# A mixture-of-experts stage that keeps each unit's output in device memory and gathers it by token, instead of turning it back on TensorE

## The diff under test

The results of all units but the last two are copied by VectorE from bank 2 to `y_out` (`keep`) and stored into the unit's own rows of `slots`; in the last unit GpSimd gathers, for each token, its two rows (a row of zeros where the unit is one of the last two) and VectorE adds them to x (`add_met`). Only the last two units use `scatter`, `back`, `y_hi` and `y_lo`. The shared expert's output in banks 4 to 7 is added to x at the start of unit 0, which frees these banks: the turned hidden chunks get a bank each (3, 4, 5) and the turned rows bank 6. The two low parts of down weights that GpSimd made in each unit (`wd_lo`, chunks 0 and 1) are made by VectorE; the orders of ScalarE, VectorE, TensorE and of the queue in a unit are changed with that. The clearing of `slots` moves from the value stage into the score stage, one transfer after each four tiles of the stream, and the four first loads of the value ring are spread over the stream.

```diff
-        slots = nc.dram_tensor("slots", (NU * P, ROW), F32, kind="Internal").ap()
+        slots = nc.dram_tensor("slots", (NU * P + 1, ROW), F32, kind="Internal").ap()
 
         ps = scope.enter_context(nc.psum_tensor("ps", [P, 8, 512], F32))
+
+        def turned_hidden(c, last):
+            return ps[:, 3 if last else 3 + c, 0:2 * P]
...
 
                         sp.wait_ge(att_ready, g * U + (s - U + 1 + SB))
...
-
-            refill1(1, CT // U // 2)
+                    sp.dma_start(slots[bass.ds(g * P - P, P), :].rearrange("p (h c) -> p h c", h=2),
+                                 blank[:, :].unsqueeze(1).to_broadcast([P, 2, ROW // 2])).then_inc(cleared, 16)
+
+            assert NU == CT // U - 1
+            sp.wait_ge(blank_ready, 1)
+            sp.dma_start(slots[NU * P:NU * P + 1, :].rearrange("p (h c) -> p h c", h=2),
+                         blank[0:1, :].unsqueeze(1).to_broadcast([1, 2, ROW // 2])).then_inc(cleared, 16)
+            refill1(1, 8)
             for s in range(R2):
                 sp.dma_start(ring2[:, s, :, :], ctx_in[s]).then_inc(ring2_full[s], 16)
-            refill1(CT // U // 2, CT // U)
+                refill1(8 + 2 * s, 10 + 2 * s)
...
-            sp.wait_ge(blank_ready, 1)
-            for u in range(NU):
-                sp.dma_start(slots[u * P:(u + 1) * P, :].rearrange("p (h c) -> p h c", h=2),
-                             blank[:, :].unsqueeze(1).to_broadcast([P, 2, ROW // 2])).then_inc(cleared, 16)
...
-            def load_unit(u, expert_, first=False):
+            def load_unit(u, expert_, first=False, store=True):
                 for c in range(CH):
                     if not first:
                         sp.wait_ge(up_lo_ready, u * CH + (c + 1 - CH))
                     sp.dma_start(raw_u[c][:, :, :], up_in[expert_ * 2 + c] if c < 2 else up_last_in[expert_]).then_inc(up_full[c], 16)
-                if not first:
-                    load_rows(u)
+                    if not first and c == 0:
+                        load_rows(u)
+                if store:
+                    sp.wait_ge(y_ready, u - 1)
+                    sp.dma_start(slots[bass.ds((u - 2) * P, P), 0:D], y_out[:, :]).then_inc(y_stored, 16)
                 for c in range(CH):
                     if not first:
                         if c < 2:
...
                     sp.dma_start(raw_d[c][:, :, :], down_in[expert_ * CH + c]).then_inc(dn_full[c], 16)
...
             for c in range(2):
                 sp.wait_ge(rows_out[c], 16 * ST)
             load_rows(0, first=True)
-            with sp.Fori(1, E) as e:
+            load_unit(1, 1, store=False)
+            with sp.Fori(2, E) as e:
...
-                sp.wait_ge(added, st + 1)
+                sp.wait_ge(added, 3 * ST + st + 1)
...
-            def down_low(u, c):
-                pool.wait_ge(dn_hi_ready, u * CH + (c + 1))
-                pool.tensor_tensor(wd_lo[c][:, :, :], raw_d[c][:, :, :], wd_hi[c][:, :, :].bitcast(F32),
-                                   ALU.subtract).then_inc(dn_lo_ready, 1)
-
-            for c in range(2):
-                pool.wait_ge(down_done, 9 + c + CREDIT)
-                down_low(0, c)
+            def gather_kept(c):
+                for st in range(ST):
+                    pool.indirect_dma_start(met[:, c, st, :], None, slots,
+                                            bass.IndirectOffsetOnAxis(kept_of[:, c, st:st + 1], 0)).then_inc(met_full[c], 16)
+
             pool.wait_ge(more_ready, 1)
             final = pool.value_load(more[0:1, 0:1], min_val=0, max_val=MORE) + (E - 1)
-            with pool.Fori(1, final + 1) as e:
-                for c in range(2):
-                    down_low(e, c)
+            pool.wait_ge(y_stored, (final - 1) * 16)
+            pool.tensor_tensor(blank[:, 0:1], blank[:, 0:1], blank[:, 1:2], ALU.add)
+            gather_kept(0)
+            gather_kept(1)
...
             def output_high(u):
+
...
+            def gathered_high(u, bank=6):
                 act.wait_ge(turned_psum, u + 1)
...
             def unit(u, first=False, last=False):
                 silu_e(u, 0)
+                down_high(u, 1)
                 if not last:
                     up_high(u + 1, 0)
+                else:
+                    output_high(u - 1)
                 if not first:
-                    output_high(u - 1)
+                    act.wait_ge(y_psum_e, u * CH)
                 down_high(u, 2)
                 silu_e(u, 1)
-                hidden_high(u, 0)
-                if not last:
-                    up_high(u + 1, 1)
+                hidden_high(u, 0, last)
                 silu_e(u, 2)
-                hidden_high(u, 1)
+                hidden_high(u, 1, last)
                 if not last:
                     gathered_high(u + 1)
+                    hidden_high(u, 2)
+                    up_high(u + 1, 1)
                     up_high(u + 1, 2)
-                hidden_high(u, 2)
-                if not last:
                     act.wait_ge(y_psum_e, u * CH + 1)
                     down_high(u + 1, 0)
-                    act.wait_ge(y_psum_e, u * CH + 2)
-                    down_high(u + 1, 1)
                 else:
+                    hidden_high(u, 2, last)
                     output_high(u)
 
             for n, i in enumerate(DOWN):
...
                 if n == SH - 2:
                     act.wait_ge(down_lo_ready, 10)
...
-            down_high(0, 1)
...
-            def turn_hidden(u, c):
+            def turn_hidden(u, c, last=False):
                 pe.wait_ge(prod_e_done, u * CH + (c + 1))
                 for t in range(2):
-                    mm = pe.transpose(ps[:, 3, t * P:(t + 1) * P], hid_e[:, c, t * P:(t + 1) * P], ident[:, :])
+                    mm = pe.transpose(turned_hidden(c, last)[:, t * P:(t + 1) * P], hid_e[:, c, t * P:(t + 1) * P],
...
-            def turn_gathered(u):
+            def turn_gathered(u, bank=6):
                 pe.wait_ge(xg_full, u * 16 + 16)
                 for k in range(KC):
-                    mm = pe.transpose(ps[:, 1, k * P:(k + 1) * P], xgn[:, k * P:(k + 1) * P], ident[:, :])
+                    mm = pe.transpose(ps[:, bank, k * P:(k + 1) * P], xgn[:, k * P:(k + 1) * P], ident[:, :])
                 mm.then_inc(turned_psum, 1)
 
-            def scatter(u, last=False):
-                pe.wait_ge(back_ready, u + 1)
-                pe.wait_ge(y_lo_ready, u + 1)
+            def scatter(n):
+
+                pe.wait_ge(back_ready, n + 1)
+                pe.wait_ge(y_lo_ready, n + 1)
                 for st in range(ST):
                     for part in (y_hi, y_lo):
-                        mm = pe.matmul(ps[:, 4 + st, :], back[:, st * P:(st + 1) * P], part[:, :], start=False,
-                                       stop=(last and part is y_lo), skip_group_check=True)
-                    if last:
+                        mm = pe.matmul(ps[:, 4 + st, :], back[:, st * P:(st + 1) * P], part[:, :],
+                                       start=(n == 0 and part is y_hi), stop=(n == 1 and part is y_lo),
+                                       skip_group_check=True)
+                    if n == 1:
                         mm.then_inc(out_psum, 1)
-                if not last:
+                if n == 0:
                     mm.then_inc(scattered, 1)
 
             def unit(u, first=False, last=False):
...
                 up(u, 0)
                 if not first:
                     down(u - 1, 2)
-                up(u, 1)
-                turn_hidden(u, 0)
-                if not first:
-                    scatter(u - 1)
-                up(u, 2)
-                pe.wait_ge(hl_ready, u * CH + 1)
-                turn_hidden(u, 1)
+                if first:
+                    pe.wait_ge(added, ST)
                 if not last:
                     turn_gathered(u + 1)
+                up(u, 1)
+                turn_hidden(u, 0, last)
+                if last:
+                    scatter(0)
+                up(u, 2)
+                if last:
+                    pe.wait_ge(hl_ready, u * CH + 1)
+                turn_hidden(u, 1, last)
+                if not first and not last:
+                    pe.wait_ge(y_ready, u)
                 down(u, 0)
-                pe.wait_ge(hl_ready, u * CH + 2)
-                turn_hidden(u, 2)
+                if last:
+                    pe.wait_ge(hl_ready, u * CH + 2)
+                turn_hidden(u, 2, last)
                 down(u, 1)
                 if last:
                     down(u, 2)
-                    scatter(u, last=True)
+                    scatter(1)
...
+            def down_low(u, c):
+                dve.wait_ge(dn_hi_ready, u * CH + (c + 1))
+                dve.tensor_tensor(wd_lo[c][:, :, :], raw_d[c][:, :, :], wd_hi[c][:, :, :].bitcast(F32),
+                                  ALU.subtract).then_inc(dn_lo_ready, 1)
...
             def read_info(u, first=False):
                 dve.wait_ge(xg_full, u * 16 + 16)
```

(121 more changed lines are left out.)

## What the kernel has to compute

```python
w = scores * in_topk                      # 512 tokens x 8 experts, two nonzero per token
gu = jnp.einsum('nh,eih->nei', x_flat, experts_gate_up)
g, u = (gu[..., :I], gu[..., I:])
h = jax.nn.silu(g) * u
expert_out = jnp.einsum('nei,ehi->neh', h, experts_down)
out = jnp.einsum('neh,ne->nh', expert_out, w)
...
x = x + (out + shared_weight * shared)
```

## Where the time went without the edit

| | before |
|---|---|
| median of three runs | 762.9 us |
| the profiled execution | 760.13 us, span 758.3 us |
| granted TensorE clock | 0.991 of full speed |
| TensorE matmul busy | 719.7 us (95%) |
| VectorE busy | 554.2 us (73%) |
| ScalarE busy | 338.1 us (45%) |
| GpSimd busy | 203.6 us (27%) |
| first turn of gathered rows, last one (L1026) | 570.7 us, 730.0 us |
| y_hi of five units in a row starts at (L637) | 643.95, 659.93, 675.77, 691.60, 707.44 us |
| three matmuls L997, L998, L999 in a row start at | 639.63, 639.86, 640.08 us |
| clearing of slots, 15 transfers of 257 KB | 13.6 us from issue to landing (median) |
| a tile of the stream in the score stage, 512 KB | 4.3 us from issue to landing (median) |

### Profiler output for the unedited kernel

One profiled execution on the slowest core, in us unless ns is written; L12 is line 12 of the kernel. 1 busy time (PEld: TensorE's weight loads), 2 busy tenths in 40 slices (PEclk: granted clock), 3 DMA queues, 4 the chain that ended last, 5 costly groups with the idle time before them and its releaser, 6 DMA issues.

```text
span 758.3 us, 10035 instructions
## 1 busy us (share of the span) xinstructions
PE 719.7 (95%) x3281; PEld 589.0 (78%) x3281; DVE 554.2 (73%) x710; ACT 338.1 (45%) x449; POOL 203.6 (27%) x137
## 2 busy tenths in 40 slices
PE   7999998999999999599999999999999899999996
PEld 6888887888887888488888887678887677777775
DVE  6488885888989988399985726494456766777764
ACT  4322221222255554356561424532335667767761
POOL 4244444444410000000000002156562234222340
PEclk9999999999999999799999999999999999999999
DMA  7045556555522359832304206122043888767841
GB/s 293 0 165 192 194 191 254 194 194 169 194 81 84 112 188 261 204 111 83 111 0 177 88 3 274 42 84 97 29 154 112 315 316 315 282 266 288 323 163 55
DMA packets 34263, 126.20 MB, mean 166 GB/s; under 512 B 4032, under 2 KB 7872, under 8 KB 31168
## 3 DMA queue, kind: packets, MB, share of 16 engines
q1 hardware_dynamic: 32592, 122.48, 45.7%
q0 software_dynamic: 640, 2.11, 0.7%
q10 hardware_dynamic: 1008, 1.32, 0.5%
HBM read 118.79 MB, written 7.10 MB: 166 GB/s over the span
## 4 chain that ended last, share of the span: by engine, by line
PE 69%; DVE 13%; issue 5%; DMA 5%; SPq 4%; ACT 3%; DVEq 0%; ACTq 0%
PE ps L833 16%; PE ps L800 7%; PE ps L796 7%; PE ps L797 7%; PE ps L743 5%; PE ps L745 5%; PE ps L744 5%; PE ps L988 4%; DVE wu_lo L1475 3%; SPq L306 3%; PE ps L1017 2%; DMA raw_u<-up_in 2%; DMA ring<-ctx_in 2%; PE ps L997 1%; PE ps L999 1%
## 5 line engine op out<-in xcount | busy, mean ns | idle before, releaser
L393 POOL TENSOR_TENSOR c_lo<-ring,c_hi 128x512 fp32r<-128x512 f32 x64 | 83.2, 1300 | 109.8 <-ACT c_hi L484 109.8
L398 POOL TENSOR_TENSOR w_lo<-raw,w_hi 128x1024 fp32r<-128x1024 f32 x11 | 26.5, 2408 | 291.6 <-ACT w_hi L611 291.5
L796 PE MATMUL ps<-qk_hi,c_hi 128*128 128x512 f32 x256 | 100.8, 394 | 2.3 <-ACT c_hi L484 2.3
L1174 DVE TENSOR_TENSOR runmax<-runmax,att 128x512 f32<-128x512 f32 x64 | 97.7, 1526 | 4.2
L797 PE MATMUL ps<-qk_lo,c_hi 128*128 128x512 f32 x256 | 100.1, 391 | 0.0
L484 ACT ACTIVATE c_hi<-ring 128x512 fp32r<-128x512 f32 x64 | 40.4, 632 | 132.3 <-PE ps L800 106.1
L430 POOL TENSOR_TENSOR wd_lo<-raw_d,wd_hi 128x1024 fp32r<-128x1024 f32 x22 | 55.2, 2528 | 120.4 <-ACT wd_hi L625 120.4
L833 PE MATMUL ps<-p_hi,d_hi 128*128 128x512 f32 x256 | 66.0, 401 | 9.5 <-ACT p_hi L513 8.9
L1475 DVE TENSOR_TENSOR wu_lo<-raw_u,wu_hi 128x2048 fp32r<-128x2048 f32 (+1 forms) x33 | 69.4, 2104 | 4.4 <-ACT wu_hi L621 4.4
L800 PE MATMUL ps<-qk_hi,c_lo 128*128 128x512 f32 x256 | 69.3, 393 | 0.0
L833 PEld LDWEIGHTS ps<-p_hi,d_hi 128*128 128x128 f32 x256 | 48.6, 192 | 21.5 <-issue 10.8
(11 more groups left out here) (284 smaller groups left out, 1508.3 us busy)
## 6 DMA issues: line engine op xcount, KB each, us to landing
ring<-stream SPq DMA_DIRECT2D x64, 512.0 KB, 4.3
raw_u<-up_in SPq DMA_DIRECT2D x22, 1024.0 KB, 5.9
raw_d<-down_in SPq DMA_DIRECT2D x33, 512.0 KB, 4.3
ring<-ctx_in SPq DMA_DIRECT2D x32, 512.0 KB, 3.2
raw<-shared_in SPq DMA_DIRECT2D x11, 768.0 KB, 4.5
raw_u<-up_last_in SPq DMA_DIRECT2D x11, 768.0 KB, 5.8
slots<-blank SPq DMA_DIRECT2D x15, 257.0 KB, 13.6
late<-wqkv_in SPq DMA_DIRECT2D x1, 3072.0 KB, 10.6
```

What stands on the lines that cost most here:

```text
L393: pool.tensor_tensor(c_lo[:, s % 2, :], ring1[:, s, 0, :], c_hi[:, s % 2, :].bitcast(F32), ALU.subtract).then_inc(lo1_ready, 1)
L796: pe.matmul(ps[:, s, :], hi, qk_hi[:, k, :], start=(k == 0), stop=False)
L1174: dve.tensor_tensor(runmax[:, :], runmax[:, :], att[:, g * U + s, :], ALU.max).then_inc(max_done, 1)
```

## A guess before measuring

The prediction took TensorE to bound the units before and VectorE after, at a period of about 14.5 us. From 762.9 us it took 12 us for nine units and added 2 us for unit 0: 753 us, range 745 to 763.

## Measured

New time over old: 0.9762, so faster.

The changed kernel takes 743.94 us (median of four runs, 742.43 to 745.13) against 762.02 us (median of four; the 762.9 us from which the forecast starts is that of three of them): a ratio of 0.9762, 95% interval 0.9736 to 0.9788. That is 18.1 us less, where about 10 were forecast and 745 us was the lower end of the range.

The account below looks back on a forecast made before the run.

Parts of the forecast that it names:

- the clearing in the score stage adds 257 KB per four tiles to a ring that has slack, so about nothing: Score stage: clearing of slots moved there adds 257 KB per four tiles to a ring with slack, costing about nothing.
- TensorE loses the eight matmuls of turning a result back: Nine of 11 units: TensorE drops scatter's eight matmuls, 1.8 us per unit, leaving about 13 us of its own work.
- VectorE sets the pace: Units: VectorE, no longer TensorE, sets the period, which becomes about 14.5 us instead of 15.84 us.
- VectorE's work in a unit: Per unit: 11.6 us plus 2.3 us of low parts less 0.5 us for back, so 13.4 us.
- each low part of 1024 columns that moved to it: Per unit: VectorE gains two low parts, each half of the 2.28 us for 2048 columns, 2.3 us together.
- The undisturbed period: Units: one every about 14.5 us, from VectorE's 13.4 us of work plus 0.7 us uncovered wait and some 0.4 us handovers.
- VectorE's one wait, for the ScalarE copy at the unit's end: Unit's end: later up low parts wait behind a 1.92 us ScalarE copy, of which 0.7 us stays uncovered.
- handovers: Each unit: some 0.4 us added to VectorE's period for handovers.
- the gain in the units, 12 us less 2 us given back: Units: 1.3 us gained in each of nine, 12 us, less about 2 us given back in unit 0.
- a way to end slower: Units: gathered rows landing up to 7.5 us after issue hold TensorE; with slow clears, period 16 us, 766 us; slower 0.11.
- unit 0, which was to cost 2 us: Unit 0: four adds of x and down low parts that ran beside it on GpSimd cost about 2 us.
- the sign: Whole kernel: predicted faster, with chances 0.82 faster, 0.07 within 0.3%, 0.11 slower.

## Looking back

### Why the prediction was too small

**The main cause of the gain is the order of one DMA queue ahead of the units, not the new units.** With the kernel before and only this order changed (clearing of the slots moved from the value stage into the score stage, four first loads of the value ring spread over the stream) it took 746.56 us, 16.1 us less than before, where the whole change saved 18.1 us. As ratios to the kernel before, timed beside each, they are 0.9783 (0.9760 to 0.9806) and 0.9762 (0.9736 to 0.9788): what the new units add to the new order, 1.6 to 2.6 us, is not clear of noise. The new units with the old order took 758.56 us, 4.1 us less than before, which is.

**The step that failed: "the clearing in the score stage adds 257 KB per four tiles to a ring that has slack, so about nothing."** What it adds there is indeed small. The step asked only what the moved work costs at its new place and never what it had cost at the old one. There 15 transfers of 257 KB, which took 21.9 us to issue, stood ahead of the next ring load. TensorE stood 8.9 us; its clock fell to half, 1.2 GHz, 4 us into that wait and stayed there for 10.2 us, so that the first 5.3 us of work went at half speed: 11.6 us lost. The page of before showed it: slice 17 of TensorE is a 5 among nines and its clock a 7. With the clearing alone moved the kernel took 751.95 us, 10.7 us less. The spread of the four ring loads was not priced at all and, added to that, is worth 5.4 us more.

**Right: TensorE loses the eight matmuls of turning a result back, and VectorE sets the pace.** VectorE's work in a unit, forecast as 13.4 us, is 13.41 us, and each low part of 1024 columns that moved to it takes 1.22 us, forecast as half of 2.28 us. The undisturbed period is 14.84 us against the forecast of 14.5 us, because VectorE's one wait, for the ScalarE copy at the unit's end, is 1.4 us, where 0.7 us for it and 0.4 us for handovers were forecast. With the rows turned later TensorE waits for VectorE ten times in the units, 12.9 us in all. That VectorE sets the pace is read from these rows; no run gave it less work.

**Mis-sized: the gain in the units, 12 us less 2 us given back.** By the medians it was 1.6 to 4.1 us. The forecast assumed that the period holds for every unit. The rows of the next unit are now turned before the second up product; they are issued behind a weight load of 1 MB and land 5.9 us after their issue (median). TensorE waited 14.0 us for them in nine units, and the clock fell to half for 3.4 us four times, in units of 16.7 to 18.0 us. The forecast named this wait, but only as a way to end slower, to which it gave little weight; it came true in part inside a faster result. With the turn alone put back behind the second hidden chunk the kernel took 736.65 us: 7.3 us less than the change, and 9.9 us less than the 746.56 us of the old units with the new queue order. So about the ten microseconds of the forecast were in the units, and the order of TensorE kept most of them from showing. That the sum came out at ten is luck, as its two terms miss in opposite ways: in the trace with the late turn the nine periods behind the first gained 7.8 us and not 12, and unit 0, which was to cost 2 us, took 14.5 us instead of 16.1 us.

**The two effects together.** The forecast missed 16 us ahead of the units and over-counted 6 to 8 us in them; the difference is the 9 us by which it was too high. That the sign was right rests on a part of the change for which it had counted nothing.

The Trainium skill, TensorE: Matmul & The Clock Gate, section "HAM oscillation — how this bites in real kernels", describes a matmul kernel whose waits for DMA bring the clock down and whose work then resumes at the low one. This case's traces agree: in a wait of 8.9 us the clock fell and the first 5.3 us of work behind it went at half; a wait of 3.5 us (its end at 672.7 us after the change) was followed by 3.4 us at half. The length of a wait alone does not tell what it costs: with the clearing in its old place and the new units a wait of 2.7 us for rows was followed by no such stretch, and after the change one of 2.2 us was.

### What to carry to other kernels

When a change moves work, price the place that it leaves as well as the one that it comes to: look for a dip of TensorE or of its clock in the slices just behind the old place, and in the queue's own rows for what was issued late. Here the bulk transfers of small pieces cost at most 1.6 us one at a time between the loads of a stream, and 11.6 us in one block ahead of a ring that another engine was draining. And an instruction of an in-order engine that needs a fresh load goes as late as its consumer allows: moving four short turns behind two more products was worth 7.3 us here, where the new units with the early turns had gained at most 2.6 us on the same queue order (746.56 to 743.94).

### What was not expected of the hardware

The issue of a transfer took longer in a block behind others. A clearing transfer took 0.55 to 5.5 us to issue before (median 1.09 us), in one block behind 4 MB of weight loads, and 0.56 us one at a time in the score stage after. Of before and of after:

```profile
L306 SPq DMA_DIRECT2D slots<-blank x15: 547/1093/5496, 278.9 to 299.8; - x15
```

```profile
L295 SPq DMA_DIRECT2D slots<-blank x15: 560/561/659, 49.1 to 203.7; - x15
```

VectorE's running maximum in the score stage (two inputs in SBUF, beside GpSimd's subtractions of the stream) also changed with nothing done to it: 1526 ns before, 1220 ns after, 1105 ns with the late turn, while GpSimd's own went from 1300 to 1371 and 1425 ns. The other runs tell what it goes with: 1514 ns for the new units with the old order of the queue, 1242 ns for the old units with the clearing alone moved, and 1084 ns for them with the whole new order. So it follows the order of the transfers and not the units; how the transfers come to change it was not tried. After the change TensorE has no wait of over 1 us in that stage, so the faster maximum gave the time nothing that these rows show.
